# Token tiles loaded transposed and cast into their slots, first weight columns made mean-free on the device, tiles centred in place

**Trace summary.** How to read it: one execution, slowest core, us unless ns; L and a number is a source line. 1 busy time by engine, 2 the same in 40 slices (tenths; PEclk the granted TensorE clock), 3 DMA queues, 4 the chain that set the end, 5 groups by cost and what they waited for, 6 DMA issues and landing times.

```text
span 2107.6 us, 27882 instructions; the slowest of 8 cores (2074.5 to 2107.6 us)
## 1 busy us (share of the span) xinstructions
PE 2001.9 (95%) x10624; PEld 1017.6 (48%) x10624; DVE 762.7 (36%) x1613; ACT 536.5 (25%) x1257; POOL 121.1 (6%) x147
## 2 busy tenths in 40 slices
PE   1789999999999999999999999999999999999896
PEld 1568844444444444444474445444446444444342
DVE  4585342403134316288448654000005132100055
ACT  2565311111111111132322123221110111111144
POOL 1044100001000000000000000000000000000000
PEclk9878899999999999999999999999999999999998
DMA  9996985928378948589868996555414888749786
GB/s 203 258 273 173 147 133 94 143 48 138 63 124 152 150 87 269 110 221 251 224 121 219 252 260 144 103 100 101 84 40 128 212 241 239 174 83 205 174 258 236
DMA packets 81523, 349.64 MB, mean 166 GB/s; under 512 B 8944, under 2 KB 41712, under 8 KB 61040
## 3 DMA queue, kind: packets, MB, share of 16 engines
q0 software_dynamic: 19296, 150.68, 43.6%
q1 hardware_dynamic: 25488, 165.72, 23.9%
q10 hardware_dynamic: 36608, 31.47, 4.6%
HBM read 416.71 MB, written 81.79 MB: 237 GB/s over the span
## 4 chain that ended last, share of the span: by engine, by line
PE 83%; DMA 10%; DVE 5%; issue 1%; ACT 1%; DVEq 0%; POOL 0%; POOLq 0%; ACTq 0%; SPq 0%
PE ps L719 75%; PE ps L697 3%; PE ps L731 3%; PE ps L684 2%; DMA ring<-wtw 2%; DMA ring<-bw 2%; DMA ring<-wtn 2%; DMA misc<-xp 1%; DMA misc<-wtw 1%; DVE ring L913 1%; DVE xT L985 1%; DMA xT<-xp 1%; DVE bst L921 1%; DMA reg<-mk 1%; DVE msum L891 1%
## 5 line engine op out<-in xcount | busy, mean ns | idle before, releaser
L719 PE MATMUL ps<-ring,xT 128*128 128x512 bf16 (+1 forms) x7808 | 1630.5, 370 | 17.0 <-DMA ring<-bw 11.9
L719 PEld LDWEIGHTS ps<-ring,xT 128*128 128x128 bf16 x7808 | 775.0, 99 | 840.1 <-issue 25.2
L828 ACT ACTIVATE evs<-ps 128x512 bf16<-128x512 f32 (+1 forms) x256 | 146.1, 571 | 1289.9 <-PE ps L719 667.3
L719 PE MATMUL ps<-misc,xT 128*128 128x512 bf16 x768 | 167.7, 379 | 2.1 <-DVE misc L913 2.1
L891 DVE TENSOR_REDUCE msum<-reg 128x2 f32<-128x2048 bf16 x56 | 127.5, 2285 | 111.5 <-DMA reg<-mk 111.4
L913 DVE TENSOR_SCALAR ring<-ring,bm 128x512 bf16<-128x512 bf16 (+1 forms) x280 | 76.3, 352 | 217.2 <-DMA ring<-wtw 217.1
L830 ACT ACTIVATE ps<-ps 128x512 f32<-128x512 f32 (+1 forms) x272 | 153.6, 565 | 0.0
L798 ACT ACTIVATE xT<-ps 128x1024 bf16<-128x1024 bf16 x128 | 120.4, 1038 | 23.1 <-PE ps L684 23.1
L1023 DVE COPY sst<-ps 128x28 f32<-128x28 f32 x16 | 2.9, 184 | 329.2 <-PE ps L697 329.2
L719 PEld LDWEIGHTS ps<-misc,xT 128*128 128x128 bf16 x768 | 75.0, 98 | 92.7 <-issue 2.5
L1093 DVE TENSOR_SCALAR misc<-xT,sst 128x2048 f32<-128x2048 bf16 x16 | 20.5, 1284 | 268.7 <-DMA y<-misc 268.5
(11 more groups left out here) (90 smaller groups left out, 738.2 us busy)
## 6 DMA issues: line engine op xcount, KB each, us to landing
ring<-bw POOLq DMA_DIRECT2D x29, 2048.0 KB, 16.3
ring<-wtw POOLq DMA_DIRECT2D x16, 2048.0 KB, 20.3
misc<-x SPq DMA_DIRECT2D x64, 512.0 KB, 10.9
reg<-mk POOLq DMA_DIRECT2D x56, 512.0 KB, 7.6
y<-misc SPq DMA_DIRECT2D x24, 1024.0 KB, 11.8
stga<-evs ACTq DMA_DIRECT2D x128, 128.0 KB, 7.2
xT<-stga SPq DMA_DIRECT2D x16, 1024.0 KB, 9.7
x1s<-xT SPq DMA_DIRECT2D x16, 1024.0 KB, 17.8
```

Source lines behind the costliest of these rows:

```text
L719: ins = pe.matmul(b[:, 0:nw], lhsT(t, k), w[:, (k - k0) * nw:(k - k0 + 1) * nw], start=(k == 0), stop=(k == KC - 1 and not low))
L828: sc.activation(out, p, AF.Copy, accum_out=acol[:, col:col + 1])
```

**Timings so far.**

| what | value |
|---|---|
| time before, median of 2 runs | 2259.17 us (2090.89 and 2427.45) |
| profiled execution, its own time | 2109.16 us |
| its span on the slowest core | 2107.6 us (cores 2074.5 to 2107.6) |
| PE / PEld / DVE / ACT / POOL busy | 95% / 48% / 36% / 25% / 6% |
| chain that ended last | PE 83%, DMA 10%, DVE 5%, ACT 1%, issue 1% |
| PE busy by fortieths of the span, in tenths | 1789999999999999999999999999999999999896 |
| granted TensorE clock by fortieths, in tenths | 9878899999999999999999999999999999999998 |

**Computes.**

```python
# per token row x (4096 features), W and base_W 4096 x 4096
x = x + layernorm(layernorm(x) @ (W * blockmask).T)   # blockmask: 32 x 32 blocks, kept if any mask element is 1
h = layernorm(x)
logits = h @ gate_W.T                                 # 28 experts, top 2, softmax over the two
lora = ((h @ lora_A) * gate * 2.0) @ lora_B           # rank 8 per expert
x = x + layernorm(h @ base_W.T + lora)
```

**Modification.** The host now lays each tile of 128 tokens out transposed, so that the load (now on GpSimd's queue, cast to bf16) writes the tile straight into its slot of `xT`. Row statistics, mean subtraction, transposes by TensorE and copies by ScalarE ahead of the first matmuls are gone, and so are the 16 unused matmuls per tile. The first 256 weight columns are masked and made mean-free (column sums on VectorE, summed over partitions by two matmuls with ones), so that the first job runs on tiles that are not yet centred; a 257th column of ones gives each token's sum. From it VectorE builds a diagonal, two matmuls with ones spread the means, and VectorE centres the tile in place for the other jobs. The narrow jobs are now five, of 256, 256, 128, 128 and 256 columns, in a written-out order; each output unit of theirs has its own store. The variance of the input rows is taken later, by ScalarE as sums of squares of the f32 rows that are loaded for the residual, and two reciprocal square roots are done together.

```diff
+WIDTHS = [256, 256, 128, 128, 256]
+NARROW = len(WIDTHS)
+C0W = NW + 2
...
-    for j in range(2):
-        a.append(Job(j * NW, NW, j, [(n, 0, 32)], ALL))
+    for j, nw in enumerate(WIDTHS):
+        a.append(Job(sum(WIDTHS[:j]), nw, j, [(n, 0, 32)], ALL))
         n += 1
-    for w, tiles in ((1, ALL), (2, ALL), (3, ALL), (4, G0), (5, G0), (6, G0),
+    for w, tiles in ((2, ALL), (3, ALL), (4, G0), (5, G0), (6, G0),
                      (7, ALL), (6, G1), (5, G1), (4, G1)):
-        a.append(Job(w * SW, SW, w + 1, [(n, 0, 16), (n + 1, 16, 32)], tiles))
+        a.append(Job(w * SW, SW, w + 3, [(n, 0, 16), (n + 1, 16, 32)], tiles))
         n += 2
...
-WARM_TO = 5
-WARM = 16
...
-AHEAD = 8
-
-
-BACKLOG = {7: [0, 1, 2, 3], 9: [4, 5, 6, 7], 11: [8, 9], 13: [10, 11],
-           15: [12, 13, 14, 15]}
+FIRST = """k0 0.0 n0 1.0 n1 0.1 2.0 n2 1.1 3.0 n3 2.1 4.0 3.1 n4 5.0 4.1 n5 6.0 5.1 n6
+7.0 6.1 n7 8.0 7.1 n8 9.0 8.1 n9 9.1 0.2 1.2 2.2 10.0 3.2 n10 4.2 11.0 10.1 n11
+5.2 6.2 7.2 11.1 8.2 9.2 10.2 12.0 11.2 n12 0.3 13.0 12.1 n13 12.2 1.3 13.1 13.2
+2.3 3.3 4.3 5.3 6.3 7.3 8.3 9.3 10.3 11.3 14.0 12.3 n14 13.3 15.0 14.1 n15 14.2
+14.3 15.1 15.2 15.3 0.4 1.4 2.4 3.4 4.4 5.4 6.4 7.4 8.4 9.4 10.4 11.4 12.4 13.4
+14.4 15.4""".split()
...
-    done = 1
-    yield "tp", None, [0]
-    for t in range(NT):
-        while done < NT and done <= t + (1 if t < 4 else 2):
-            yield "tp", None, [done]
-            done += 1
-        yield "a", JA[0], [t]
-        for e in BACKLOG.get(t, []):
-            yield "a", JA[1], [e]
-    for job in JA[2:8]:
+    for word in FIRST:
+        if word[0] == "k":
+            yield "cw", JA[0], [0]
+        elif word[0] == "n":
+            yield "mn", None, [int(word[1:])]
+        else:
+            t, c = word.split(".")
+            yield "a", JA[int(c)], [int(t)]
+    for job in JA[5:10]:
...
+SQUARES = {136: [0, 1], 137: [2, 3], 138: [4], 139: [5], 141: [6], 142: [7],
+           143: [8], 144: [9], 145: [10], 146: [11], 147: [12], 148: [13], 153:
...
+SQUARES_TH = {1: [22, 23, 24, 25], 2: [28, 29]}
...
+            def token_rows(t):
+                if t >= 8:
+                    g.wait_ge(c_mr, 2 * (t - 8) + 2)
+                g.dma_start(slot(t), xp_ap[t * 128:(t + 1) * 128, :]
+                            ).then_inc(s_x[t], 16)
+
+            def columns(c):
+
+                w, z = JA[c].nw, 32 * JA[c].n0
+                g.dma_start(wslot(c, 32 * w), wtn[:, z:z + 32 * w]).then_inc(s_n[c], 16)
...
             mask_of(0, 4)
-            g.dma_start(ring[:, 0:SLOT // 2], wtn[0][:, 0:SLOT // 2]).then_inc(s_wa, 16)
-            g.dma_start(ring[:, SLOT // 2:SLOT], wtn[0][:, SLOT // 2:SLOT]
-                        ).then_inc(s_w[0], 16)
-            for t in range(NT):
-                if t == 3:
-                    mask_of(4, 4)
-                    a_piece(JA[1], 0)
-                if t >= SHARED:
-                    normalised(t)
-                if t == 4:
-                    mask_of(8, 2)
-                if t in (8, 10, 12):
-                    mask_of(t + 2, 2)
-                if t == LAST_IN_MISC:
-                    g.wait_ge(c_xn, LAST_IN_MISC + 1)
-                    g.wait_ge(c_xq, LAST_IN_MISC + 1 - SHARED)
-                    a_piece(JA[2], 0)
-            g.wait_ge(c_xn, LAST_IN_RING + 1)
-            g.wait_ge(c_xq, LAST_IN_RING + 1 - SHARED)
-            a_piece(JA[2], 1)
+            first_half(0)
+            first_half(1)
+            token_rows(0)
+            token_rows(1)
+            mask_of(4, 4)
+            columns(1)
+            for t in range(2, 10):
+                token_rows(t)
+            mask_of(8, 2)
+            columns(2)
+            token_rows(10)
+            token_rows(11)
+            mask_of(10, 2)
+            columns(3)
+            token_rows(12)
+            token_rows(13)
+            mask_of(12, 4)
+            columns(4)
+            token_rows(14)
+            token_rows(15)
             mask_of(16, 8)
-            a_piece(JA[3], 0)
-            made = 24
-            for j in range(3, len(JA)):
+            a_piece(JA[5], 0)
+            a_piece(JA[5], 1)
+            mask_of(24, 8)
+            a_piece(JA[6], 0)
+            made = 32
...
-            for t in range(NT):
-                if xprev(t) is not None:
-                    sy.wait_ge(c_xn, xprev(t) + 1)
-                    if xprev(t) >= SHARED:
-                        sy.wait_ge(c_xq, xprev(t) + 1 - SHARED)
-                if t == 1:
-                    sy.wait_ge(s_me[2], 16)
-                if t == 2:
-                    sy.wait_ge(s_w[0], 16)
-                sy.dma_start(xf(t), xp_ap[t * 128:(t + 1) * 128, :]
...
+            def between(tiles, nbuf):
+                end = 4 * (tiles[-1] + 1)
+
+                def load_rows(n0, n1):
+                    for n in range(n0, min(n1, end)):
+                        load_xr(n // 4, n % 4)
+
+                n = 4 * tiles[0] + nbuf
+                load_rows(4 * tiles[0], n)
+                load_y(tiles[0])
...
-                pe.wait_ge(c_ev, CNT.rows_done["tp" if kind == "a" else "th", t])
+                if kind == "a0":
+                    pe.wait_ge(s_x[t], 16)
+                elif kind == "a":
+                    pe.wait_ge(c_cd, t + 1)
+                else:
...
-            def warm(n):
-
-                wait_bank(pe, n)
-                for k in range(WARM):
-                    pe.matmul(bank(n)[:], lhsT(0, k), slot(0)[:, 0:512],
-                              start=True, stop=True)
...
+                elif kind == "cw":
+
+                    pe.wait_ge(c_on, 1)
+                    pe.wait_ge(c_ws, 1)
+                    wait_bank(pe, u)
+                    pe.matmul(bank(u)[:, 0:NW], ones[:], whi, start=True, stop=False)
+                    pe.matmul(bank(u)[:, 0:NW], ones[:], wlo, start=False, stop=True
+                              ).then_inc(c_cw, 1)
+                    u += 1
+                elif kind == "mn":
+
+                    pe.wait_ge(c_dg, tiles[0] + 1)
+                    wait_bank(pe, u)
+                    pe.matmul(bank(u)[:, 0:128], ones[:], diag[:, 0:128],
+                              start=True, stop=False)
+                    pe.matmul(bank(u)[:, 0:128], ones[:], diag[:, 128:256],
+                              start=False, stop=True).then_inc(c_mn, 1)
+                    u += 1
+                elif kind == "th":
...
+                    ow, sw = (NW + 1, C0W) if job is JA[0] else (nw, nw)
...
-            def normalised(t):
-                sc.wait_ge(c_r0, t + 1)
-                if xprev(t) is not None:
-                    sc.wait_ge(c_tp, 4 * (xprev(t) + 1))
-                n = 2048 if t >= SHARED else D
-                sc.activation(xn(t)[:, 0:n], xf(t)[:, 0:n], AF.Identity,
-                              bias=S("nm0", t)).then_inc(c_xn, 1)
+            def squares(n):
+
+                b, uses, _ = XR[n]
+                if n == 0:
+                    sc.wait_ge(c_nm, 1)
+                else:
+                    sc.wait_ge(c_xv, n)
+                sc.wait_ge(s_xr[b], 16 * (uses + 1))
+                sc.activation(junk[:], xr(n), AF.Square, bias=S("nm0", n // 4),
+                              accum_out=S("xv", n)).then_inc(c_xv, 1)
...
+                        for n in SQUARES.get(m, []):
+                            squares(n)
...
-            def token_stats(t):
-                v.wait_ge(s_x[XSET[t]], 16 * (xuse(t) + 1))
-                for c in range(8):
-                    vf(v.bn_stats(bst[:, 6 * c:6 * c + 6],
-                                  xf(t)[:, 512 * c:512 * (c + 1)]))
-                vw()
-                vf(v.bn_aggr(S("mv0", 2 * t, 2), bst[:]))
-                vw()
-                v.tensor_scalar(S("nm0", t), S("mv0", 2 * t), -1.0, None,
-                                ALU.mult).then_inc(c_r0, 1)
+            first = wslot(0).rearrange("p (k n) -> p k n", k=KC, n=C0W)
+
+            def column_sums(h):
+
+                s3 = wsum.rearrange("p (a n) -> p a n", a=2, n=NW)
+                v.wait_ge(s_n[0] if h else s_wa, 16)
+                for k in range(16 * h, 16 * h + 16, 2):
+                    w2 = first[:, k:k + 2, 0:NW]
+                    if k == 0:
+                        continue
+                    vw()
+                    vf(v.tensor_tensor(s3, first[:, 0:2, 0:NW] if k == 2 else s3,
+                                       w2, ALU.add))
+
+            def column_means():
+
+                vw()
+                s3 = wsum[:, 0:NW]
+                vf(v.tensor_tensor(s3, s3, wsum[:, NW:2 * NW], ALU.add))
+                vw()
+                s3 = s3.rearrange("p (b z) -> p b z", b=8, z=32)
+                vf(v.tensor_tensor(s3, s3, bm[:, 0:8].unsqueeze(2).to_broadcast(
+                    [128, 8, 32]), ALU.mult))
+                vw()
+                vf(v.tensor_copy(whi, wsum[:, 0:NW]))
+                vw()
+                v.tensor_tensor(wlo, wsum[:, 0:NW], whi, ALU.subtract
```

(183 more changed lines are left out.)

222 lines of the change are left out of this document (104 added, 118 removed), and 8 rows, old and new, of the table SQUARES.

**After the run.** Slower: a run takes 1.6% more time than it did.

| | kernel before | changed kernel |
|---|---|---|
| time, median of all runs | 2090.52 us (10 runs) | 2124.97 us (11 runs) |
| ratio, 95% interval | | 1.0157, 1.0114 to 1.0200 |
| profiled execution: span, slowest core | 2107.6 us | 2120.3 us |
| spans of the eight cores | 2074.5 to 2107.6 us | 2091.6 to 2120.3 us |

The change made the kernel slower by 1.6%, some 33 us. The 2259.17 us given ahead of the change is the median of two runs, one of which was disturbed (2427.45 us); the ratio compares undisturbed runs.

What follows compares the result with a forecast made beforehand. TensorE was taken as the limit after 380 us; the first phase, 57 + 18 + 268 + some 6, near 350 us, would end 23 to 26 us sooner than 373, giving 2070 us from 2095, range 2030 to 2110 us.

Steps and rivals of the forecast that it cites:

- first phase: First 380 us, to the end of 1,024 weight columns: near 350 us after the change, 23 to 26 us less than 373.
- I expect little: After the first 380 us: TensorE is the limit before and after the change, so little was expected there.
- the strongest way to the other side: ScalarE's squares wait for rows between evictions mid-kernel, or a cold clock stretches the first 150 us: near 2140 us.
- where the first phase ended before: Kernel before: narrow jobs end near 266 us, the first wide job, with 1,024 columns done, near 373 us.
- a start from 2095 us: Whole kernel before the change: an undisturbed time near 2095 us, from which the gain gives 2070 us.
- 57 us to the first unit: Start: first weights land near 40 us, VectorE's sums, mean and correction cost 15 to 20 us more.
- 18 us of waiting for the second columns: After two units, TensorE waits an estimated 18 us for masks 4 to 7 and the second columns.
- 268 us of matmuls at a clock of 0.81: Narrow jobs after the change: 2,048 matmuls of 256 columns at 0.131 us each, 268 us.
- some 6 us of small matmuls and waits: First phase after the change: the last term of the sum that ends near 350 us, some 6 us.
- centring a tile: First phase, VectorE: one pass over 4,096 columns, an estimated 5 us, hidden by the written order.
- What the change removes from TensorE: First phase: 66 us of TensorE work removed, half given back as 512 columns move to the lower clock.

**Why the prediction was wrong.**

I forecast 2070 us, a gain of about 1%, from a first phase (up to the end of the first 1,024 weight columns) shortened by 23 to 26 us and a rest that stays as it was. The kernel took 2125 us, 1.6% more than before: the first phase brought nothing to the whole (with all of the change but this phase taken back, and the variance left out, the ratio was 1.0010), and the middle lost 19 to 39 us, core for core.

**The failed step and the main cause: the middle of the kernel, from 910 to 1,200 us, which I put at nothing ("I expect little" behind 380 us).** On the slowest core TensorE waited there 15.7 us for weights that VectorE masked late and 13 us for banks that ScalarE emptied late; before, 2.5 us in all. Around the stalls it also ran slower: over the cores it was busy 3 to 14 us longer with the same units, at a mean granted clock of 0.95 to 0.98 instead of 0.99 to 1.00. Experiments split the loss in two.

- *The sums of squares wait for a load, in ScalarE's order, ahead of the copies out of TensorE's banks: about 20 of the 33 us.* With the squares kept at their places but reading a resident tile the ratio fell from 1.0157 to 1.0063 (0.0094 of 2,090 us), with the same 73.5 us of squares; so it is the wait, not the work. The trace shows waits of 13.61 and 16.80 us for residual rows with one bank emptied between them. The page "Perfetto Trace Analysis" of the Trainium skill (Tensor Engine Instruction) calls ScalarE's queue strictly first in, first out, and the trace agrees: the copies stood behind the square.
- *A chain of square roots moved ahead of VectorE's adds: about 11 us.* It made a tile's store to memory leave some 5 us later against the weight loads: in the mean over the cores 2.8 us after a load of 2 MB (4 MB before the cast), instead of 2.4 us before it with the chain put back. Issued 3.3 to 4.6 us before the load, the store landed in 5.8 to 8.2 us; 2.5 to 4.5 us after it, in 31.6 to 39.0 us. VectorE has to wait for that store before it can normalise the tile in place, and the masking of the next weights stands behind that in its order. Without the squares' wait the ratio was 1.0058 to 1.0063 (1.0116, with an interval of 1.0044 to 1.0189, in the kernel that only leaves the squares out); with the chain put back as well it is 1.0007.

The squares' wait was taken away first and the chain put back second. The chain put back with the squares still waiting was not run, so the two shares hold for this order alone.

The prediction named the first of these as the strongest way to the other side, at 2140 us, and left it out of its sum. The mechanism was right and the time 15 us too high. The second was not seen at all: I did not follow VectorE's moved instructions to what stands behind them.

**A second failed step: where the first phase ended before.** I put its end at 373 us, from the slowest core, where the 256-column matmuls ran at a clock of 0.81, and took that clock for all narrow matmuls, after the change too. It was one of two such cores. Windows of the kernel before, 150 to 200 us (length; busy time of PE, PEld, DVE, ACT and POOL with their instructions; granted clock, DMA share, GB/s), on core 0,

```profile
150.00:200.00 50.00, 49.84 (x519) 45.15 (x517) 39.26 (x58) 32.31 (x69) 23.91 (x9) 1.00 0.87 236
```

and on core 5, the page's:

```profile
150.00:200.00 50.00, 50.00 (x421) 42.26 (x419) 31.71 (x47) 24.78 (x58) 17.89 (x6) 0.81 0.84 222
```

Six cores ran the same narrow job at the full clock or near it and had 1,024 columns done at 352 to 363 us; two needed 377. After the change TensorE was done at 352 to 360 us on all eight. So two cores gained 20 and 21 us, nearly what I forecast, and the other six nothing. The time of the profiled execution, 2109 us, came from these two cores (2106.8 and 2107.6 us; the others 2074.5 to 2083.7), while six of the ten runs of the kernel before took 2086 to 2091 us: judging by these times alone, a start from 2095 us had little of that gain in it.

**A third: the waits within the phase.** My sum was 57 us to the first unit, 18 us of waiting for the second columns, 268 us of matmuls at a clock of 0.81 and some 6 us of small matmuls and waits: 350 us. I took centring a tile, an estimated 5 us, as hidden by the written order. On core 4 the first unit started at 58.04 us, and up to 357 us TensorE was busy for 249 us, at a mean clock of 0.92, and idle for 50. What ended its waits from 58 to 357 us (total, times, longest):

```profile
PE ps L717 <- DVE misc L1006: 18.3, 8, 3.6
PE ps L767 <- DVE ring L947: 15.1, 1, 15.1
PE ps L767 <- DVE xT L1010: 10.6, 6, 4.8
...
PE ps L767 <- ACT ps L872: 5.7, 4, 2.6
```

The wait for the second columns (L947) was sized right, and so was the centring pass (L1010, 4.4 us). But centring was not hidden: TensorE waited 18.3 us for the diagonals (L1006) and 10.6 us for the centred tiles. That the sum came within 10 us of the measured end is luck: the matmuls took some 20 us less than in it, at the higher clock, and the waits some 26 us more.

What the change removes from TensorE was sized about right and came back as idle time. The sums of the windows from 0 to 350 us on core 0, before,

```profile
sum 350.00, PE 278.53 PEld 195.16 DVE 184.73 ACT 149.37 POOL 71.59; mean PE 39.79 PEld 27.88 DVE 26.39 ACT 21.34 POOL 10.23
```

and after, with two of its windows:

```profile
150.00:200.00 50.00, 41.55 (x459) 36.30 (x458) 30.73 (x27) 11.16 (x58) 0.53 (x1) 0.97 0.44 81
...
250.00:300.00 50.00, 40.06 (x491) 36.88 (x492) 17.13 (x12) 15.71 (x91) 1.59 (x3) 0.93 0.37 67
...
sum 350.00, PE 241.74 PEld 213.20 DVE 179.46 ACT 59.00 POOL 29.29; mean PE 34.53 PEld 30.46 DVE 25.64 ACT 8.43 POOL 4.18
```

TensorE is busy 37 us less and idle 37 us more. The windows show DMA shares of 0.44 and 0.37, while on core 4 GpSimd, which issues the loads, waits 198.1 us in all for mask sums of VectorE before it may load tiles over the mask pieces. And ScalarE waited 87.0 us for places to store the narrow units: with eight places instead of four that was 28.9 us, and TensorE had the 1,024 columns done 3 to 7 us sooner, with no gain in the whole time (1.0156). How much of the phase the held loads cost was not tried.

**What to carry to other kernels.**

An instruction that waits for memory, put into the queue of the engine that empties the matmul's banks, can stop the matmul when the load is late, however short it is: here 1.15 us of work, behind waits of 13.61 and 16.80 us. Its wait is the price to look for, not its work. Before moving work on an engine that has time to spare, follow what stands behind it in that engine's order: here a chain of some 4 us, moved, cost about 11 us of the kernel, because a store slipped behind a large load. And read a phase's end and its clock on several cores before taking the slowest one's for the kernel's, and on the engine that does the work: here the copies behind it lagged by 5 to 7 us.

**What the runs showed of the hardware.**

- Two cores of one die, 4 and 5, held a granted clock of 0.81, between the two levels of 1.2 and 2.4 GHz (0.50 and 1.00), from about 130 to 260 us of the kernel before, while cores 6 and 7 of that die ran the same stage at 1.00 and the other die at 0.97 to 1.00 in the mean. The page "TensorE: Matmul & The Clock Gate" of the Trainium skill (Part 1, Seeing it yourself) describes a limiter that takes a whole die to 13/16 = 0.8125; the value agrees with the trace here, the whole die does not.
- A 1 MB store landed after 5.8 to 8.2 us when it was issued 3.3 to 4.6 us before a weight load of 2 MB (4 MB before the cast) on another queue, and after 31.6 to 39.0 us when it was issued 2.5 to 4.5 us after it. The page "DMA: Bandwidth & Descriptors" of the Trainium skill (Queues, rings and completion order) says that an engine serves the queues with work in turn, packet by packet; the trace shows the late landing, and not how the engines' time was shared.
- After TensorE had stood still in the middle of the changed kernel (core 4, 15.67 us up to 947.57 us), its granted clock was 0.50, the lower level, from 940 to 950 us, and 0.96 from 950 to 960 us; in the kernel before, on that core, it was 1.00 from 890 to 1,040 us.
